# A one-core language-model layer: one-hots and key tiles handed to ScalarE, a search spread over ten experts, and queues reordered around them

## The chip, the cores and the metric

The kernel runs on one core of a Trainium2 chip. The metric is the device time of one execution in microseconds (us), lower is better. The core's engines run side by side, each with its own instruction stream, and meet only at semaphores: TensorE (PE; its weight loads are listed as PEld), VectorE (DVE), ScalarE (ACT), GpSimd (POOL) and SyncE (SP), which here only issues DMAs.

## What is computed

The input is 16 sequences of 512 token ids from a vocabulary of 16. One layer of a language model is applied to them, in three steps:

```python
h = concat(emb_table[ids], upsample(stft_mag(onehot(ids))) @ proj_w + proj_b)   # 16 x 512 x 128
h = h + attn(layernorm(h))   # linear attention, 8 heads of 64
#   q = softmax(q over d) * d**-0.5 ; k = softmax(k over the sequence)
#   out = layernorm((k^T v)^T q @ w_out^T) * gamma
h = h + ffn(layernorm(h))    # 32 experts, each picks its 256 tokens with the largest router probability
#   y[token] += G * (silu(x W_up[group] + b_up) W_down[expert] + b_down)
```

A batch has only 8 x 16 = 128 distinct rows up to position 455 (8 frames of the transform by 16 ids), and 16 more for the last frame. So everything up to the router is computed once per distinct row: 16 tiles of 128 rows, one per batch, and 2 tiles (numbers 16 and 17) that hold the last-frame rows of eight batches each. The softmax of the keys over the sequence becomes a sum over rows weighted with how often each row occurs.

## The kernel before

The program writes out one instruction stream per engine by hand, in one block each, with named semaphores between them; the order in each stream is the order of the code.

- **Front** (0 to about 48 us). TensorE spreads each batch's keys (id plus 16 times the frame) over the partitions with `spread_key(b)` (L704), two PSUM banks (6 and 7) in turn. VectorE compares them with the partition number in `onehots(b)` (L1363), which gives the one-hot matrix `oh` and, by its accumulator, the counts `cnt`. In between the transform is done, and the factors of all projections are computed (L762 to L773), split into three bf16 parts by `first_part`, `second_part` (ScalarE), `remainder` (VectorE) and `third_part` (GpSimd, L585), written to DRAM by `write_tables(g)` (L506) and read back by `read_tables(g)` and `read_slot(j)` on SyncE's queue. After the last one-hots VectorE makes the inverse deviations (L1420), the last frame's one-hots (L1427) and the absent mask (L1434); TensorE turns and spreads these (L790, L794), and VectorE multiplies them into `sels` (L1443).
- **Column maxima of the keys.** For each of 18 tiles TensorE makes 4 products (L804) into bank 5, 6 or 7, and VectorE reduces each 128x512 tile to 4 maxima (L1450; two halves for tiles 16 and 17, L1454). They are negated (L1461), turned and copied by ScalarE (`nm`, L1216), and are added to the keys by a product (L832). The rows `lsh` that select them are turned by TensorE between the key tiles (L812) and copied by ScalarE (L1213).
- **Attention loop** (L893), 20 steps over 18 tiles with `expand_q`, `expand_k`, `expand_u`, `context` and `rows_out` on TensorE.
- **Layer norms, router, table** (135 to 172 us). ScalarE normalizes the 18 tiles (`normed`, L1268), takes the router's exponentials, makes the second bf16 part of `h1` (L1283), and copies the turned probabilities into `pbis` (`turned`, L1246: one large copy and four copies of 32x32). SyncE writes the row table with 18 DMAs (L558, L561).
- **Search of the thresholds.** For each half of the experts (16 each) a threshold is found in 15 rounds: three counts on VectorE (`counts`, L1639), a total on TensorE (`total`, L981), a digit on VectorE (`digits`, L1648). The first half's rounds run alone, and TensorE makes the token rows beside them (`token_rows`, L963), which ScalarE copies (`copied`) into five buffers and SyncE writes out. Then come marks (L1001), ranks (L1014), blocks, and lists of rows and tokens for two experts at a time (`listed`, L1745).
- **Experts** (205 us to the end). GpSimd gathers an expert's rows with two indirect DMAs (L672), TensorE does `gathered`, `up`, `down`, ScalarE the activation, VectorE scales (`scaled`, L1749), and GpSimd adds the rows to the output with two indirect DMAs (L686), at most one expert's scatters in flight. The second half's 15 rounds lie in experts 0 to 7, two per expert: VectorE at L1792 to L1811, TensorE's totals inside `up` (L1093) and at L1142.

`spin(n, bank)` (L699) issues n products whose result nobody reads.

## Time and profile before

| | |
|---|---|
| time, median of 3 runs | 432.39 us (432.31 to 432.82) |
| the profiled execution's own time | 433.43 us |
| its span, first to last instruction | 431.6 us |
| mean granted TensorE clock | 0.854 of full speed |
| PE, PEld busy | 335.4 us, 246.2 us |
| DVE, ACT, POOL busy | 266.6 us, 163.0 us, 236.8 us |

The page's first part gives each engine's busy time over the whole span, its second part the same in 40 slices of 10.8 us; its fourth part follows the work that ended last back to the start. The timeline gives single instructions, and the stretch table gives the busy time of each engine between two points of time. Busy time says little here, since each stage waits for another engine.

### The profile page before, as it was taken

The numbers are of one execution on the slowest core, as the hardware profiler recorded it, in microseconds if no ns is written. First come the engines' busy times: TensorE is split into PE (matmuls) and PEld (weight loads), VectorE is DVE, ScalarE is ACT, GpSimd is POOL, SyncE is SP. The second block draws the span as 40 slices with busy tenths as digits, with TensorE's granted clock in tenths as the row PEclk, the third lists the DMA queues.
The fourth block names the chain that finished last, engine by engine and source line by source line (L and its number), as shares of the span: only waits on it lengthen the run. The fifth ranks groups of instructions, "written<-read, shape, count | busy, mean of one in ns | idle before, by whom it ended". The sixth has DMA issues, their size and how long they took to land.

```text
span 431.6 us, 7381 instructions
## 1 busy us (share of the span) xinstructions
PE 335.4 (78%) x2634; PEld 246.2 (57%) x2634; DVE 266.6 (62%) x920; ACT 163.0 (38%) x323; POOL 236.8 (55%) x223
## 2 busy tenths in 40 slices
PE   7949699999998888888979687886866767656710
PEld 2527267787787645554557475764745655545610
DVE  6789789887878888776896877766132211221000
ACT  4432486555654781232232222333322322222300
POOL 3242085565542200000777777688887788888652
PEclk9975889999999599998985867999688867898875
DMA  6577952000002114840223222323333333333321
GB/s 155 152 241 205 301 194 69 2 0 3 2 2 87 44 32 108 246 148 2 53 38 46 41 43 42 50 34 51 40 49 51 40 48 50 40 49 50 40 22 14
DMA packets 39618, 31.10 MB, mean 72 GB/s; under 512 B 7825, under 2 KB 34871, under 8 KB 39583
## 3 DMA queue, kind: packets, MB, share of 16 engines
q1 hardware_dynamic: 27199, 20.96, 16.6%
q0 software_dynamic: 12384, 9.68, 15.7%
q8 instruction: 21, 0.34, 0.3%
q14 instruction: 14, 0.11, 0.1%
HBM read 18.67 MB, written 11.95 MB: 71 GB/s over the span
## 4 chain that ended last, share of the span: by engine, by line
PE 41%; POOL 18%; DVE 17%; issue 11%; DMA 6%; SPq 3%; ACT 2%; POOLq 0%; DVEq 0%; ACTq 0%
POOL out_dram L686 13%; DVE arB L1630 5%; POOL arC L672 5%; PE ps L864 4%; PE ps L785 4%; PE ps L875 4%; PE ps L1100 4%; PE ps L1110 4%; PE ps L702 4%; PE ps L865 3%; DMA arC<-rows,rowi 3%; DMA out_dram<-arC,toki 3%; SPq L561 3%; PE ps L919 2%; PE ps L988 1%
## 5 line engine op out<-in xcount | busy, mean ns | idle before, releaser
L686 POOL DMA_INDIRECT out_dram<-arC,toki x64 | 103.7, 1621 | 32.3 <-issue 15.5
L672 POOL DMA_INDIRECT arC<-rows,rowi x64 | 65.2, 1020 | 31.8 <-issue 18.0
L1756 DVE TENSOR_SCALAR arC<-ps,arC 128x128 f32<-128x128 f32 x64 | 19.5, 346 | 97.0 <-PE ps L1110 93.4
L1100 PE MATMUL ps<-arC,arA 128*128 128x256 f32 (+1 forms) x192 | 67.5, 493 | 15.0 <-ACT arC L1325 15.0
L1110 PEld LDWEIGHTS ps<-arA,arC 128*128 128x128 f32 (+1 forms) x384 | 64.0, 246 | 5.9 <-issue 3.0
L1110 PE MATMUL ps<-arA,arC 128*128 128x128 f32 (+1 forms) x384 | 62.7, 328 | 0.8 <-DVE arC L1756 0.8
L1333 ACT ACTIVATE arC<-ps,bup 128x256 f32<-128x256 f32 (+1 forms) x96 | 43.1, 472 | 50.2 <-PE ps L1100 49.9
L1100 PEld LDWEIGHTS ps<-arC,arA 128*128 128x128 f32 (+1 forms) x192 | 37.8, 216 | 30.0 <-ACT arC L1325 23.4
L1325 ACT ACTIVATE arC<-ps 128x256 f32<-128x256 f32 x32 | 12.3, 383 | 83.1 <-PE ps L1087 83.1
L1630 DVE SCALAR_TENSOR_TENSOR arB<-arB,cand 128x288 bf16<-128x288 f32 x84 | 39.2, 517 | 1.0
L644 POOL TENSOR_TENSOR arB<-arB,rq 128x512 f32<-128x512 f32 x18 | 18.7, 1042 | 34.4 <-issue 21.6
L1087 PE MATMUL ps<-cf,arC 128*128 128x128 f32 x64 | 14.7, 316 | 26.2 <-DMA arC<-rows,rowi 26.1
L702 PE MATMUL ps<-oh,cb 128*128 128x512 bf16 x108 | 30.5, 417 | 0.0
L864 PE MATMUL ps<-arC 128*64 128x129 f32 x256 | 28.3, 282 | 0.2
L865 PE MATMUL ps<-arC 128*64 128x129 f32 x256 | 27.5, 273 | 0.0
L785 PE MATMUL ps<-arA,cb 120*128 120x512 bf16 (+1 forms) x90 | 24.8, 371 | 1.8 <-DVE arB L1485 1.0
L635 POOL TENSOR_SCALAR arC<-arC,cf 128x512 f32<-128x512 f32 x16 | 25.0, 1563 | 0.0
L1087 PEld LDWEIGHTS ps<-cf,arC 128*128 128x128 f32 x64 | 7.4, 157 | 29.7 <-DMA arC<-rows,rowi 29.1
L988 PEld LDWEIGHTS ps<-part,cf 128*128 128x128 f32 x64 | 10.9, 210 | 22.8 <-DVE arB L1630 22.3
L988 PE MATMUL ps<-part,cf 128*128 128x4 f32 x64 | 12.5, 266 | 12.3 <-DVE arB L1630 12.2
L864 PEld LDWEIGHTS ps<-arC 128*64 128x64 f32 x256 | 17.9, 136 | 6.8 <-issue 6.8
L1235 ACT ACTIVATE arB<-ps 128x512 f32<-128x512 f32 x18 | 10.7, 596 | 28.3 <-PE ps L919 28.3
(280 smaller groups left out, 659.8 us busy)
## 6 DMA issues: line engine op xcount, KB each, us to landing
out_dram<-arC SPq DMA_DIRECT2D x16, 256.0 KB, 2.8
arA<-in_w_up SPq DMA_DIRECT2D x1, 1364.0 KB
arA<-in_w_down SPq DMA_DIRECT2D x1, 1360.0 KB
arA<-factors SPq DMA_DIRECT2D x6, 216.0 KB
rows<-arB SPq DMA_DIRECT2D x1, 1024.0 KB
arC<-rows,rowi POOLq DMA_INDIRECT x64, 2.6
out_dram<-arC,toki POOLq DMA_INDIRECT x64, 3.3
arA<-factors SPq DMA_DIRECT2D x6, 144.0 KB
```

Source lines behind the costliest of these rows:

```text
L635: nc.gpsimd.tensor_scalar(ekm[:, b % 2, :], ekl[:, b // 8, :], cfv("lastsel")[:, b % 8:b % 8 + 1], None, ALU.mult)\
L672: pool.indirect_dma_start(xg[:, e % 4, h, :], None, table, bass.IndirectOffsetOnAxis(ap=rowi[:, 2 * e + h:2 * e + h + 1], axis=0))\
L686: pool.indirect_dma_start(out, bass.IndirectOffsetOnAxis(ap=toki[:, 2 * n + h:2 * n + h + 1], axis=0), eo[:, n % 4, h, :], None, compute_o ...
L702: mm(ps[:, bank, :], left, right, start=True, stop=True)
L785: return mm(o, sel1[0:KS, i % 3, :], rb[:, i // 3, lo_:hi_], start=True, stop=stop)
L864: mm(d, ek[:, b % 2, c], uu[:, b % 2, h, :], start=True, stop=False)
L865: last = mm(d, ekm[:, b % 2, c], uu[:, 2 + b // 8, h, :], start=False, stop=True)
L988: mm(ps[:, TOTALS[h], 0:4], cfv("sameexp"), part, start=True, stop=True).then_inc(total_counts, 1)
L1100: mm(ps[0:n, 1 + k, 0:CAP], wup[:, e // GS, k * P:k * P + n], xgT[:, e % 2, :], start=True, stop=True).then_inc(up_ready, 1)
L1110: last = mm(ps[:, 4, h * P:(h + 1) * P], actT[0:n, e % 2, k, h * P:(h + 1) * P], wdn[0:n, e, k, :], start=k == 0, stop=k == FT - 1)
L1333: A_(actT[0:r, n % 2, k, :], ps[0:r, 1 + k, 0:CAP], ACT.Silu, bias=bup[0:r, k, n // GS:n // GS + 1]).then_inc(hidden_ready, 1)
L1630: return vec.scalar_tensor_tensor(out=junk[j], in0=pbis[h], scalar=threshold, in1=wbis, op0=op, op1=ALU.mult, accum_out=part[:, j:j + 1])
```

## The change

1. **One-hots.** The keys of batches 3 and 4 go to ScalarE: Square(p - key), then Relu(1 - that), with the accumulator as count. The keys' products use banks 2 and 3 as well (`KEY_BANK`), wait for other one-hots (`KEY_FREE`), and are issued earlier; several spins between them go.
2. **Queues.** On SyncE the six `read_slot` pairs come ahead of `write_tables(0)`; on GpSimd two of the seven third parts come behind `wsh`. VectorE waits for that write before the first `q`.
3. **Key tiles.** They are made in the order `TURNS` (0, 6, 7, 1, 8, 9, ...). Every third is reduced by VectorE as before; the ten others are copied by ScalarE to bf16 (`ktb`), and VectorE folds five at a time by three maxima of halves and one reduction (`folded`).
4. **Shift rows.** Their turns come behind the key tiles; the last eight rows are turned and copied between the negated maxima and the first keys. The first key product precedes `expand_q(1)`.
5. **Ahead of the search.** The 32-column tails of the turned probabilities are made by VectorE's transpose in place of eight small copies; ScalarE's square root and exponential table come ahead of the first `normed`; 5 tiles are normalized ahead of the exponential and 13 behind, not 10 and 8; 12 spins, not 18; `third(0, 4)` goes into the first round.
6. **Marks.** ScalarE signals each of its mark copies, so that the scan and most of the ranks wait for one fewer; 2 spins ahead of the ranks, not 5. The gathers wait for the output writes, not the scatters.
7. **Second search.** The rounds lie in experts 0 to 9 (`SPANS`: 2, 1, 2, 1, ... per expert), and the marks, ranks, lists and steps behind them move two or three experts back.

```diff
+        TURNS = [p // 3 if p % 3 == 0 else 5 + 2 * (p // 3) + p % 3 for p in range(B)] + [B, B + 1]
+        COPIED = [p for p in range(B) if p % 3]
+        REDUCED = [p for p in range(NB) if p not in COPIED]
+        KEY_BANK = {0: 6, 1: 7, 2: 6, 3: 2, 4: 3, 5: 7, 6: 6, 7: 7, 8: 6, 9: 2, 10: 3, 11: 7, 12: 6, 13: 7, 14: 6, 15: 7}
+        KEY_FREE = {2: 1, 5: 2, 6: 3, 7: 4, 8: 5, 11: 6, 12: 7, 13: 10, 14: 11, 15: 12}
...
-        SECOND = {10: 3, 12: 4}
-        LISTED = {0: 2, 1: 3, 3: 4, 5: 5, 7: 6, 8: 7, 11: 8} | {e: e // 2 + 3 for e in range(13, E - 6, 2)}
+        SPANS = ((0, 1), (2,), (3, 4), (5,), (6, 7), (8,), (9, 10), (11,), (12, 13), (14,))
+        SECOND = {12: 3, 15: 4}
+        LISTED = {0: 2, 1: 3, 3: 4, 5: 5, 7: 6, 9: 7, 13: 8, 14: 9} | {e: e // 2 + 2 for e in range(16, E - 4, 2)}
...
-            sp.wait_ge(part3_ready, 7)
-            write_tables(0)
             sp.wait_ge(tables_in_dram[2], 2 * 16)
             sp.wait_ge(tables_in_dram[3], 3 * 16)
             for j in SLOTS:
                 read_slot(j)
+            sp.wait_ge(part3_ready, 7)
+            write_tables(0)
             read_tables(0)
...
+            for p, i in enumerate(TURNS):
+                pe.wait_ge(scaled_sel_ready, i // 4 + 1)
+                if p >= 3:
+                    if p - 3 in COPIED:
+                        pe.wait_ge(kt_copied, COPIED.index(p - 3) + 1)
+                    else:
+                        pe.wait_ge(kt_used, REDUCED.index(p - 3) + 1)
...
+            turn_shift(3, B, 2)
+            turn_shift(1, 0, 8)
...
+            expand(ps[:, 2, :], ORDER[0], KC, KC + HD, stop=False)
+            pe.wait_ge(kt_copied, len(COPIED))
+            turn_shift(6, 8, 8)
...
-            spin(18, 6)
+            spin(12, 6)
...
-            spin(5, 4)
+            spin(2, 4)
             ranks(0)
...
+            for q, b in enumerate((3, 4)):
+                act.wait_ge(act_keys_spread, q + 1)
+                A_(key_square[q], ps[:, KEY_BANK[b], :], ACT.Square, scale=-1.0, bias=cfv("pidx")).then_inc(key_squared, 1)
+                act.wait_ge(key_squared, q + 1)
+                A_(oh[:, b, :], key_square[q], ACT.Relu, scale=-1.0, bias=1.0, accum_out=cnt[:, b:b + 1])\
+                    .then_inc(act_onehots_ready, 1)
...
+            for t, p in enumerate(COPIED):
+                act.wait_ge(kt_ready, p + 1)
+                A_(ktb[:, t].rearrange("p j r -> p (j r)"), ps[:, 5 + p % 3, :], ACT.Copy).then_inc(kt_copied, 1)
...
+            shift_rows(3, B, 2, 1)
+            shift_rows(1, 0, 8, 2)
+            act.wait_ge(shift_turned, 3)
             A_(nm, ps[:, 1, :].bitcast(BF16)[0:KR, 0:HD], ACT.Copy).then_inc(shift_ready, 1)
+            shift_rows(6, 8, 8, 4)
...
-            turned(pbis[0], (0, 1), 2)
-            turned(pbis[1], (2, 3), 3)
-            normed(10, NB)
+            for h in range(2):
+                act.wait_ge(pairs_turned, h + 2)
+                A_(pbis[h][:, 0:2 * P], ps[:, 2 * h, 0:2 * P], ACT.Copy).then_inc(pairs_ready, 1)
+            normed(5, NB)
...
+            def folded(t0, t1):
+                dve.wait_ge(kt_copied, t1)
+                for w in (64, 32, 16):
+                    done(vec.tensor_tensor(ktb[:, t0:t1, :, 0:w], ktb[:, t0:t1, :, 0:w], ktb[:, t0:t1, :, w:2 * w], ALU.max))
+                i0 = B - len(COPIED)
+                return vec.tensor_reduce(mx[:, :, i0 + t0:i0 + t1].rearrange("p j t -> p t j"), ktb[:, t0:t1, :, 0:16],
+                                         AX.X, ALU.max)
+            for p, i in enumerate(TURNS):
+                if p in COPIED:
+                    continue
+                if p == B - 1:
+                    folded(0, 5)
+                dve.wait_ge(kt_ready, p + 1)
...
+            done(folded(5, len(COPIED)))
...
+            dve.wait_ge(probs_ready, 2)
+            for h in range(2):
+                vec.transpose(pbis[h][:, 2 * P:BC], pr[:, h, B:NB].rearrange("p i e -> p (i e)")).then_inc(tails_ready, 1)
...
-                if 1 <= e <= 7:
-                    digits(1, 2 * e - 1)
-                if e <= 7:
-                    counts(1, 2 * e)
+                if 1 <= e < len(SPANS):
+                    digits(1, SPANS[e - 1][-1])
+                if e < len(SPANS):
+                    counts(1, SPANS[e][0])
...
+                if e < len(SPANS):
+                    for k in SPANS[e][1:]:
+                        digits(1, k - 1)
+                        counts(1, k)
```

## Rows read from the trace of the kernel before

**Rows 1.** the page, parts 1 and 2: busy us, share, instructions; granted clock

```profile
PE 335.4 (78%) x2634; PEld 246.2 (57%) x2634; DVE 266.6 (62%) x920; ACT 163.0 (38%) x323; POOL 236.8 (55%) x223
...
PEclk9975889999999599998985867999688867898875
```

**Rows 2.** the page, part 4: the chain that ended last, by line

```profile
POOL out_dram L686 13%; DVE arB L1630 5%; POOL arC L672 5%; PE ps L864 4%; PE ps L785 4%; PE ps L875 4%; PE ps L1100 4%; PE ps L1110 4%; PE ps L702 4%; PE ps L865 3%; DMA arC<-rows,rowi 3%; DMA out_dram<-arC,toki 3%; SPq L561 3%; PE ps L919 2%; PE ps L988 1%
```

**Rows 3.** stretch table: us; busy PE, PEld, DVE, ACT, POOL; clock; DMA; GB/s

```profile
50.00:54.00 4.00, 3.22 (x10) 1.21 (x9) 2.33 (x5) 3.92 (x6) 0.52 (x1) 0.50 0.90 294
...
67.00:71.57 4.57, 4.57 (x51) 3.60 (x50) 4.31 (x10) 2.90 (x4) 2.72 (x3) 1.00 0.35 97
```

**Rows 4.** stretches, first scatter to next expert's: experts 2, 3, 8, 12

```profile
230.61:238.15 7.54, 7.17 (x32) 5.71 (x32) 4.68 (x24) 1.66 (x4) 5.29 (x4) 0.53 0.33 53
...
238.15:245.09 6.94, 4.12 (x25) 3.12 (x25) 6.56 (x31) 2.14 (x5) 5.20 (x5) 0.96 0.27 38
...
273.08:280.94 7.86, 6.26 (x105) 5.63 (x106) 5.68 (x17) 3.35 (x9) 5.38 (x5) 1.00 0.33 50
...
301.23:307.65 6.42, 4.61 (x14) 3.54 (x15) 1.46 (x6) 1.80 (x4) 5.20 (x5) 0.60 0.33 46
```

**Rows 5.** GpSimd timeline, scatters: start us, us, instruction, [idle before, releaser]

```profile
217.16 1.78 POOL L686 DMA_INDIRECT out_dram<-arC,toki  x1 [0.95 <-DVE arC L1756]
...
280.94 1.72 POOL L686 DMA_INDIRECT out_dram<-arC,toki  x1 [1.57 <-DMA out_dram<-arC,toki]
```

**Rows 6.** VectorE's timeline: the one-hots and the scales in the front

```profile
17.57 0.75 DVE L1366 TENSOR_SCALAR_CACHE_REDUCE oh<-ps,cf 128x512 bf16<-128x512 f32 x1 [1.86 <-PE ps L710]
...
28.89 0.26 DVE L1420 RECIPROCAL s<-invs 128x18 f32<-128x18 f32 x1
...
30.65 0.18 DVE L1434 TENSOR_SCALAR absent<-cnt 128x18 bf16<-128x18 f32 x1
```

**Rows 7.** stretch table: the microsecond in which the first key tile starts

```profile
33.00:34.00 1.00, 1.00 (x12) 1.00 (x11) 1.00 (x3) 0.47 (x2) 0.70 (x5) 0.50 0.09 23
```

**Rows 8.** timelines of TensorE and ScalarE: products of three key tiles; one copy

```profile
33.60 1.49 PE L804 MATMUL ps<-arC,arA 121*128 121x128 bf16 x12
...
17.25 0.60 ACT L1185 ACTIVATE arB<-ps 128x512 bf16<-128x512 f32 x1 [0.64 <-PE ps L762]
```

**Rows 9.** VectorE's timeline: maxima, and instructions like those of the folds

```profile
29.31 0.68 DVE L1427 SCALAR_TENSOR_TENSOR ohl<-arC,cf 128x448 bf16<-128x448 bf16 x1
...
35.09 6.06 DVE L1450 TENSOR_REDUCE mx<-ps 128x4 f32<-128x512 f32 x10
...
45.66 1.41 DVE L1454 TENSOR_REDUCE mxl<-ps 128x16 f32<-128x256 f32 x4
...
212.21 0.93 DVE L1720 TENSOR_SCALAR arB<-cb,bx 128x256 bf16<-128x256 bf16 x4
```

**Rows 10.** ScalarE's timeline: eight shift rows; the first exponential of the keys

```profile
40.91 1.02 ACT L1213 ACTIVATE lsh<-ps 72x1024 bf16<-72x1024 bf16 x1 [7.43 <-PE ps L812]
...
50.08 0.69 ACT L1223 ACTIVATE arC<-ps,s 128x512 f32<-128x512 f32 x1 [1.22 <-PE ps L832]
```

**Rows 11.** timelines of ScalarE and VectorE: what stands ahead of the search

```profile
152.08 2.11 ACT L1283 ACTIVATE arC<-arB 128x2304 bf16<-128x2304 f32 x1
...
156.68 3.19 ACT L1272 ACTIVATE arB<-arA,nbias,rstd 128x128 f32<-128x128 f32 x8
...
155.79 0.50 DVE L1630 SCALAR_TENSOR_TENSOR arB<-arB,cf 128x288 bf16<-128x288 f32 x1
```

**Rows 12.** timelines of ScalarE and TensorE: sixth copied batch, the product behind

```profile
174.98 0.60 ACT L1293 ACTIVATE arC<-ps 128x512 f32<-128x512 f32 x1 [5.77 <-DMA out_dram<-arC]
...
175.63 0.84 PE L973 MATMUL ps<-arC,oh 128*128 128x128 bf16 x12 [0.64 <-ACT arC L1293]
```

**Rows 13.** timelines of TensorE and VectorE: between the marks and the ranks

```profile
196.93 2.29 PE L702 MATMUL ps<-oh,cb 128*128 128x512 bf16 x5
...
199.90 0.29 DVE L1704 TENSOR_SCALAR arB<-ps 128x128 bf16<-128x128 f32 x1 [1.60 <-PE ps L1031]
```

More of the change, by code:

```diff
@@ L598, in _ @@
             nc.gpsimd.tensor_scalar(rowsq[:, 1], tile2, fm[0:2 * V, 3:4], None, ALU.mult).then_inc(norm_rows, 1)
-            for n in range(7):
+            for n in range(5):
                 third_part(n)
@@ L663, in _ @@
             pool.wait_ge(table_written, 18 * 16)
+            for b in range(5):
+                pool.wait_ge(token_rows_written[b], 16 * len(range(b, B, 5)))
             for n in range(-3, E):
@@ L676, in _ @@
                 if n >= 0:
-                    if n == 0:
-                        for b in range(5):
-                            pool.wait_ge(token_rows_written[b], 16 * len(range(b, B, 5)))
                     pool.wait_ge(eo_ready, n + 1)
@@ L779, in _ @@
             mm(ps[:, 5, 2 * NB + 1:2 * NB + 2], vsel, fm[0:2 * V, 3:4], start=True, stop=True).then_inc(norms_spread, 1)
-            for b in range(12, B):
-                spread_key(b)
+            spread_key(15)
             def expand(o, i, lo_, hi_, stop=True):
@@ L889, in h0_tiles @@
                 last.then_inc(h0_again, 1)
-            pe.wait_ge(shift_ready, 4)
-            expand_k(0)
+            pe.wait_ge(shift_ready, 3)
+            mm(ps[:, 2, :], lsh[:, ORDER[0], :], nm[:, :], start=False, stop=True).then_inc(k_ready, 1)
+            expand_q(1)
             for n in range(NB + 2):
@@ L925, in _, with turn @@
             h0_tiles(4)
-            def turn(tile, banks):
-                c = 2 * P if banks[0] == banks[1] else 0
+            def turn(bank, tile):
                 for k in range(2):
-                    tp(ps[:, banks[0], k * P:(k + 1) * P], tile(8 * k, 8 * k + 8), ident)
-                tp(ps[0:2 * EH, banks[1], c:c + P], tile(B, NB), ident).then_inc(pairs_turned, 1)
+                    last = tp(ps[:, bank, k * P:(k + 1) * P], tile(8 * k, 8 * k + 8), ident)
+                return last
             pe.wait_ge(context_scaled, B)
@@ L1092, in up @@
                 for k in range(FT):
-                    if k == 1 and 2 <= e <= 9:
-                        total(1, 2 * e - 4)
-                    if k == 1 and e == 10:
+                    if k == 1 and 2 <= e < len(SPANS) + 2:
+                        total(1, SPANS[e - 2][0])
+                    if k == 1 and e == len(SPANS) + 2:
                         total(1, ROUNDS)
@@ L1141, in _ @@
                     down(e)
-                if 1 <= e <= 7:
-                    total(1, 2 * e - 1)
-                if e == 8:
+                if 1 <= e <= len(SPANS):
+                    for k in SPANS[e - 1][1:]:
+                        total(1, k)
+                if e == len(SPANS):
                     thresholds(1)
-                if e == 9:
+                if e == len(SPANS) + 1:
                     marks(1)
@@ L1416, in _ @@
             vec.tensor_scalar(lnv, lnv, EPS * EPS, None, ALU.max).then_inc(h0_var, 1)
-            for b in range(13, B):
-                onehots(b)
             dve.wait_ge(s_ready, 1)
@@ L1624, in _ @@
             third(B, 2)
-            third(0, 4)
             dve.wait_ge(diffs_spread, 1)
```

169 lines of the change are left out of this document (90 added, 79 removed).

## The prediction

> **What bounds the kernel now.** I read the page's first two parts to see that no engine is busy throughout: TensorE shows 335.4 us of 431.6 and VectorE 266.6, and the granted clock falls to 5 in slices 4 and 14 [rows 1]. So shares decide nothing, and I went on to the chain that ended last. It has GpSimd's scatters first (13%), then VectorE's counts (5%) and gathers (5%), then TensorE's lines with 4% each [rows 2]. That says four regimes, one after the other. In the front and the key maxima VectorE runs nearly without a pause. The attention loop is TensorE's: one step takes 4.57 us, in which PE is busy for all 4.57 at full clock [rows 3]. The first search is a round trip between VectorE and TensorE. The experts are GpSimd's in the long run, 6.42 us each with PE busy 4.61, but not while the second search runs, where they take 7.54 and 6.94 [rows 4]. The change leaves the attention loop's and the first search's inner steps alone, so each part below is priced by how much sooner the next regime starts.
>
> **One-hots: 2.6 us on VectorE's path.** VectorE makes one one-hot per 0.67 us (0.75 less the overlap with the next instruction), and stood idle for 1.86 us before the one that starts at 17.57, as its keys came behind a factor product [rows 6]. Two one-hots leave, 1.34 us. Keys 7 to 10 are now spread before that product, so four one-hots fill the 1.86. What comes new is some 0.6 us of waits, for ScalarE's first parts and for the square root, that one-hots 13 to 15 had covered. 1.34 + 1.86 - 0.6 = 2.6: the reciprocal that started at 28.89 starts at 26.3, the mask of 30.65 at 28.05 [rows 6]. ScalarE's four new activations of some 0.6 us each [rows 8] with their waits are 2.7 us, in a pause of 3.8 us that it has before the copies of w_vo; they cost nothing.
> The first key tile needs also the keys' table back from DRAM. It would now start at 31.0 in place of 33.60. All traffic ahead had ended when the DMA share fell to 0.09 at 33.0 [rows 7], so that is the latest, and the table's read was issued ahead of most of it; I take no wait, and 1.0 us as the other bound, because VectorE is busy with `sels` until 32.5 anyhow.
>
> **Key tiles: about nothing, after all.** Twelve products of 128x128 take 1.49 us, 0.43 per tile [rows 8]. A bank's turn is product (0.63 until the last one ends), copy or maximum (0.6), and two handovers: 1.35 us per three tiles, against 3 x 0.61 = 1.83 now, where VectorE sets the pace (6.06 us for ten) [rows 9]. But the folds lie behind. With VectorE free at 32.5, its reduction of the 13th tile ends at 38.6. Then come fold one, the 16th tile (0.6), the two last (1.41 for four halves, 1.33 net [rows 9]) and fold two.
> A fold is 1280, 640 and 320 columns of maxima, a reduction of 320 columns and three waits. No row has a maximum of two bf16 tensors. From 0.61 us at 512 columns and 0.35 at 256, a 32-bit column costs 1.02 ns and an instruction 0.09 us; the 16-bit comparison with 0.23 us at 256 costs 0.55 ns per column; the 16-bit operation of two tensors, 0.68 us at 448, costs 1.32 [rows 9]. The reduction is 0.42 in all cases and the waits 0.12. So a fold is 2240 x 0.55 ns + 0.27 + 0.54 = 2.0 us at the low end, 3.1 at the 32-bit rate, 3.8 at the high end. I take 2.0: the fold's operands are dense and 16-bit like the comparison's, while the 448-column operation broadcasts one operand and accumulates. Then the maxima are complete at 38.6 + 2.0 + 0.6 + 1.33 + 2.0 = 44.5, where they were at 47.1: the 2.6 us of the one-hots are kept and nothing is added. At 3.1 they are complete at 46.7, at 3.8 at 48.1.
> The Trainium skill (VectorE: DVE Perf Modes, section "The perf-mode tier table (the rule you actually need)") says that a two-tensor operation reaches twice the speed when all is 16-bit in SBUF, and a reduction never does. By that rule a fold is near my low end; by the 448-column row, which is all 16-bit too, it would be at the high end, so row and rule part here.
>
> **Ramp into attention: +0.4.** Ahead of the first exponential ScalarE now copies eight shift rows, 1.02 us, which it did in an idle time of 7.43 us before [rows 10]. The key product no longer waits for `expand_q(1)`, which gives back about 0.6. Net the first exponential comes 0.4 us later behind the maxima. The moved table write and its new wait on VectorE are covered if it lands by 45, some 6 us after its issue; the slots' reads end by then. The third parts behind `wsh` are covered, as GpSimd is idle there. Front in all: 2.6 - 0.4 = **2.2**, of which I count 2.1 for the rounding of the fold.
>
> **Ahead of the search: 0.55.** The eight tail copies leave, four tiles' normalization moves behind the exponential, and the exponential can start 0.8 us earlier. VectorE's first count, at 155.79, would come 1.4 us earlier less 0.2 for `third(0, 4)` in round one [rows 11]. But most of that is not kept. Round 9's total stands behind the token rows that waited 0.64 us for the sixth copy, and this waited 5.77 us for the first output write, which SyncE issues behind the 18 table writes [rows 12]. These start when the last tile is normalized. ScalarE's sum to there: 5 tiles at 0.40, the exponential at 150.7, 0.6, the copy of 2.11, two copies of 0.38 and 13 tiles at 0.40 (3.19 for eight [rows 11]) end at 159.3; now it is 159.87. So 0.55 is kept, and the rest becomes a longer wait. Bounds: 0.2 if the transposes (two of 32 columns) cost more than a small copy, 1.2 if the write is not the limit. Six fewer spins could lower the clock for a few turns, 0.1 us at most.
>
> **Marks: 1.3.** The five spins end at 199.0, later than all that the ranks need, and VectorE waits 1.60 us for the ranks [rows 13]. With two spins TensorE is free at 197.75; the scan can start 0.35 us earlier, and its last product can start at 198.15, not 199.58. That is 1.4, less 0.1 for a lower clock. The wait for output writes ahead of the first gather costs nothing, as the last is issued at 192.5, ten us before. From there to the first scatter at 217.16 [rows 5] all moves with it.
>
> **Second search: 2.7.** The first scatters of experts 0 and 9 lie 63.78 us apart [rows 5], 7.09 each. At GpSimd's own pace, 6.42 [rows 4], it would be 57.8: 6.0 is the most to be had. Now five of ten experts have one round only. Where the clock was 0.53, PE was busy for 7.17 of 7.54 us; at 0.96 it was 4.12 of 6.94 and VectorE 6.56 [rows 4]. One round less takes 2.1 us from VectorE (three counts of 0.44, a digit, two steps of 0.25), but only the total's 0.3 to 0.45 from TensorE at the lower level. So I take 6.45 for an expert with one round, 6.85 for one with two, 7.4 for the marks (7.86 now [rows 4], with some lead by then), and set eleven intervals against each other: 5 x 6.85 + 5 x 6.45 + 7.4 = 73.9, against 63.78 + 2 x 6.42 = 76.6. That is 2.7. The list of experts 16 and 17 comes two experts later, close to its gather; I count nothing for it.
>
> **The sum.** 2.1 + 0.55 + 1.3 + 2.7 = 6.65. The profiled execution took 433.43 us (431.6 of span); 433.43 - 6.65 = 426.8. The median of the runs is 1.04 lower than that execution: **425.7 us**.
>
> **Rivals.** (a) The folds run at the 32-bit rate: 2 x 1.1 us are lost, 427.9, or 429.3 at 3.8 us each. For it speaks the 448-column row, against it the comparison's. (b) The experts do not get faster, as TensorE at the lower clock sets their time: 2.7 less, 428.4. PE busy 7.17 of 7.54 speaks for it. With (a) as well it is 430.6. (c) The experts run at GpSimd's pace from the start: 6.0 for 2.7, 422.4; the 6.42 at a clock of 0.60 speaks for it [rows 4]. (d) Slower than before: with fewer spins and another ramp TensorE's clock stays at its lower level into the attention loop. In the ramp it is 0.50, and only then full [rows 3]. A step has no idle time, so at half clock it costs up to 4.57 more; two steps are 9.1, and 425.7 + 9.1 = 434.8. It decides from 1.5 steps on. Against it: the ramp's own work hardly changes.
>
> **How the numbers follow.** Forecast 0.44, (a) 0.16, (b) 0.15, both 0.05, (c) 0.12, (d) 0.08. The range goes from 421.8, (c) with the second bound of the search's start, to 430.6. About 0.2% (0.9 us) is what a measurement can tell from no change. Faster: all but (d) and a small part of "both", 0.88; same 0.04; slower 0.08.
>
> **What would show it.** Right: the reciprocal (L1420 in the kernel before) near 26.3; four fold instructions of 0.75, 0.4, 0.25 and 0.4 us; maxima complete near 44.6; a wait of some 1.5 us for the sixth copy; VectorE's wait for the first ranks near zero; scatters of experts 1 to 9 closer than 6.8 us on average. Wrong: a table read that holds up the first key tile, TensorE waiting for ScalarE's key copies beyond 1.35 us per three tiles, a half clock past 60 us, or GpSimd waiting for a list at experts 16 and 17.

## The result, and the profile after

The changed kernel takes 429.58 us (median of 7 runs), the kernel before 432.82 in the same comparison: 0.9921 times, with an interval of 0.9894 to 0.9948. That is 3.4 us of gain where 6.65 was forecast. Two more comparisons of the same pair gave 0.9931 [0.9905, 0.9957] and 0.9903 [0.9869, 0.9938]. The profiled execution took 429.19 us, 4.2 less than the profiled one of before. Some executions of every kernel take 4 to 12 us longer, among them the profiled ones of early_shift, early_no_copies, search_only and no_experts, whose first products come some 9 us later: the ratios leave such executions out, and from the fronts of these four traces only lengths of stretches are read.

The page of the changed kernel, parts 1 and 2 (busy us; granted clock), which answers to [rows 1]:

```profile
PE 326.4 (76%) x2607; PEld 241.3 (56%) x2617; DVE 265.7 (62%) x916; ACT 170.7 (40%) x331; POOL 239.5 (56%) x223
PEclk9976789999999689998998996798988788866875
```

ScalarE's busy time rose by 7.7 us (copies of key tiles and two one-hots), VectorE's fell by 0.9 only: most of what ScalarE took from it came back as folds. The granted clock has its low slices at other places than before; that becomes important below. The chain that ended last [rows 2] is led by GpSimd's scatters as before, now with 15%.

From the two profiled executions, in us. "Forecast" is what the prediction's parts say for the same stretch:

| stretch | before | after | gain | forecast |
|---|---|---|---|---|
| start to the reciprocal | 28.89 | 26.73 | 2.16 | 2.6 |
| start to the maxima | 47.10 | 46.43 | 0.67 | 2.5 |
| start to the first exponential of the keys | 50.08 | 50.08 | 0.00 | 2.1 |
| from there to GpSimd's memset behind the search | 142.05 | 141.71 | 0.34 | 0.55 |
| from there to expert 0's first scatter | 25.03 | 22.84 | 2.19 | 1.3 |
| first scatters, expert 0 to expert 12 | 84.07 | 81.55 | 2.52 | 2.7 |
| expert 12's to expert 31's | 121.06 | 121.79 | -0.73 | 0 |

So the front gave nothing, and the rest looks near the forecast, apart from the marks. The last two rows will not stand so once more traces are taken into account.

VectorE's timeline of the changed kernel in the front (start us, us, instruction, [idle before, releaser]); it answers to [rows 6, 9]:

```profile
26.73 0.27 DVE L1468 RECIPROCAL s<-invs 128x18 f32<-128x18 f32 x1 [0.28 <-ACT invs L1245]
...
27.57 0.68 DVE L1475 SCALAR_TENSOR_TENSOR ohl<-arC,cf 128x448 bf16<-128x448 bf16 x1 [0.36 <-issue]
...
33.68 0.68 DVE L1512 TENSOR_REDUCE mx<-ps 128x4 f32<-128x512 f32 x1
35.13 0.69 DVE L1512 TENSOR_REDUCE mx<-ps 128x4 f32<-128x512 f32 x1 [0.77 <-PE ps L828]
...
40.12 1.70 DVE L1499 TENSOR_TENSOR arC<-arC 128x1280 bf16<-128x1280 bf16 x3
41.85 0.49 DVE L1501 TENSOR_REDUCE mx<-arC 128x20 f32<-128x320 bf16 x1
42.26 0.68 DVE L1512 TENSOR_REDUCE mx<-ps 128x4 f32<-128x512 f32 x1
42.85 1.40 DVE L1516 TENSOR_REDUCE mxl<-ps 128x16 f32<-128x256 f32 x4
44.18 0.81 DVE L1499 TENSOR_TENSOR arC<-arC 128x1280 bf16<-128x1280 bf16 x1
45.02 0.85 DVE L1499 TENSOR_TENSOR arC<-arC 128x640 bf16<-128x640 bf16 x2
45.91 0.49 DVE L1501 TENSOR_REDUCE mx<-arC 128x20 f32<-128x320 bf16 x1
46.43 0.23 DVE L1522 TENSOR_TENSOR mx<-mx,mxl 128x64 f32<-128x64 f32 x1
```

VectorE now takes one tile in three, 0.69 us, and stands idle for 0.77 before the next: 1.46 us per three tiles. A fold is 1.70 + 0.49 us, 2.14 and 2.25 us with its waits.

The ramp that follows, on ScalarE's and TensorE's timelines of the changed kernel; it answers to [rows 10]:

```profile
47.88 0.59 ACT L1267 ACTIVATE nm<-ps 72x512 bf16<-72x512 bf16 x1 [4.72 <-PE ps L877]
48.06 1.06 PE L835 MATMUL ps<-cb,arC 128*72 128x128 bf16 x8
48.92 0.63 PE L925 MATMUL ps<-nm,lsh 72*128 72x512 bf16 x1
49.16 1.02 ACT L1261 ACTIVATE lsh<-ps 72x1024 bf16<-72x1024 bf16 x1 [0.69 <-PE ps L835]
...
50.08 0.67 ACT L1275 ACTIVATE arC<-ps,s 128x512 f32<-128x512 f32 x1
```

TensorE turns eight shift rows and ScalarE copies them between `nm` and the first exponential. From the maxima to that exponential it is 3.65 us, in the first trace of the kernel before 2.98.

Three rows stand for the later parts: the sixth copied batch, the first ranks on VectorE and expert 0's first scatter. They answer to [rows 12], [rows 13] and [rows 5]:

```profile
174.64 0.60 ACT L1344 ACTIVATE arC<-ps 128x512 f32<-128x512 f32 x1 [6.28 <-DMA out_dram<-arC]
...
198.00 0.29 DVE L1772 TENSOR_SCALAR arB<-ps 128x128 bf16<-128x128 f32 x1 [0.33 <-PE ps L1066]
...
214.63 1.62 POOL L702 DMA_INDIRECT out_dram<-arC,toki  x1 [0.30 <-DVE arC L1824]
```

The copy waits 0.51 us longer than before for the output write, so part of what is gained ahead of the search is not kept; VectorE's wait for the ranks fell from 1.60 to 0.33.

### The profile page after: what moved, and what is told of

It is laid out like the page before. It is cut to its first block, busy times and chain, and to the rows that moved or that the text cites. A ratio compares the mean times of both kernels' runs of the same rounds, so it can differ in the third digit from the quotient of the medians.

```text
span 427.4 us, 7357 instructions
## 1 busy us (share of the span) xinstructions
PE 326.4 (76%) x2607; PEld 241.3 (56%) x2617; DVE 265.7 (62%) x916; ACT 170.7 (40%) x331; POOL 239.5 (56%) x223
## 3 DMA queue, kind: packets, MB, share of 16 engines
HBM read 18.67 MB, written 11.95 MB: 72 GB/s over the span
## 4 chain that ended last, share of the span: by engine, by line
PE 37%; POOL 21%; DVE 16%; issue 13%; DMA 6%; ACT 3%; SPq 3%; POOLq 0%; DVEq 0%; ACTq 0%
POOL out_dram L702 15%; POOL arC L691 6%; PE ps L807 4%; PE ps L897 4%; PE ps L908 4%; PE ps L1135 4%; DVE arB L1698 3%; PE ps L898 3%; DMA out_dram<-arC,toki 3%; SPq L576 3%; PE ps L1145 3%; DMA arC<-rows,rowi 2%; PE ps L718 2%; PE ps L953 2%; ACT arB L1323 1%
## 5 line engine op out<-in xcount | busy, mean ns | idle before, releaser
L691 POOL DMA_INDIRECT arC<-rows,rowi x64 | 66.2, 1035 | 30.2 <-issue 18.0
L1145 PEld LDWEIGHTS ps<-arA,arC 128*128 128x128 f32 (+1 forms) x384 | 61.9, 239 | 6.1 <-issue 2.7
L1145 PE MATMUL ps<-arA,arC 128*128 128x128 f32 (+1 forms) x384 | 60.4, 319 | 0.8 <-DVE arC L1824 0.8
L718 PE MATMUL ps<-oh,cb 128*128 128x512 bf16 x91 | 25.7, 409 | 0.8 <-issue 0.4
```

Of the source, the lines that this page charges most:

```text
L691: pool.indirect_dma_start(xg[:, e % 4, h, :], None, table, bass.IndirectOffsetOnAxis(ap=rowi[:, 2 * e + h:2 * e + h + 1], axis=0))\
L718: mm(ps[:, bank, :], left, right, start=True, stop=True)
L1145: last = mm(ps[:, 4, h * P:(h + 1) * P], actT[0:n, e % 2, k, h * P:(h + 1) * P], wdn[0:n, e, k, :], start=k == 0, stop=k == FT - 1)
```

## The experiments

Theory A: what the front gained at the reciprocal was lost again in the key tiles, by the copies and folds themselves, and in the ramp. Rival B: the front is worth 2.1 us and something else took it away. Times of the experiments are given as ratios to the kernel before on the same chip.

### Parts of the change alone

The change's diff falls into separate pieces, so three kernels are the kernel before with some of them. The core of each:

```diff
 front_only: parts 1 to 4 (one-hots, queues, key tiles, shift rows)
+        COPIED = [p for p in range(B) if p % 3]
 search_only: parts 5 and 6
-            spin(5, 4)
+            spin(2, 4)
             ranks(0)
 experts_only: part 7
-        SECOND = {10: 3, 12: 4}
+        SPANS = ((0, 1), (2,), (3, 4), (5,), (6, 7), (8,), (9, 10), (11,), (12, 13), (14,))
+        SECOND = {12: 3, 15: 4}
```

> The kernel before with parts 1 to 4 of the change alone (one-hots, queues, key tiles, shift rows). Theory A, from the two traces: the front gains 2.2 us at the reciprocal and 1.4 at the selections, then loses it again, 0.75 us in the key tiles and folds and 0.7 us in the ramp, where eight shift rows are copied behind the maxima; first key exponential at 50.1 us as in the kernel before, time within 0.6 us of before. Rival B, the working of the prediction: the front is worth 2.1 us and another part of the change took it away; then this kernel is 1.5 to 2.1 us faster than before.

> The kernel before with parts 5 and 6 alone (normalization order, tail columns, fewer spins, order of the ranks' products, waits of the first gather). By the traces: 0.4 to 0.6 us ahead of the search and 1.7 from the last token rows to the first scatter, 2.1 to 2.3 us faster than before (the prediction had 1.85 for both). Rival: the experts give it back, under 1 us faster.

> The kernel before with part 7 alone (the second search's rounds spread over ten experts, lists and seconds moved). If the gain in the experts is its own: 2.0 to 2.7 us faster than before, the first scatters of experts 0 and 12 being 81.5 us apart in place of 84.1. Rival: the gain there came from the higher granted clock, which came from the earlier work; then less than 1 us faster.

A fourth kernel, no_experts, has all but part 7:

> The changed kernel without part 7 (the second search's rounds placed as in the kernel before). If part 7 is worth what the stretch by stretch comparison at like clocks gives (1.7 gained from expert 6 to 9, 0.9 lost from 9 to 12, 0.4 in 0 to 6): 1.0 to 1.3 us slower than the changed kernel. If it is worth the 2.5 that the first two traces show: 2.3 to 2.7 us slower. Rival: no difference, since the experts behind it give it back.

Measured: front_only 0.9946 [0.9924, 0.9967], search_only 0.9944 [0.9926, 0.9962], experts_only 0.9955 [0.9934, 0.9976], no_experts 0.9929 [0.9900, 0.9958]. Each alone is worth 2.0 to 2.4 us; the three ratios multiplied would be 0.9846, or 6.7 us, which is the forecast. Together they give 0.992. Added last, part 7 brings little: no_experts has 0.9929 and the whole change 0.9918 on average, 0.5 us apart with an uncertainty of some 1.5. That rules out the 2.3 to 2.7 of no_experts' expectation, but does not tell the 1.0 to 1.3 from the rival "no difference".

front_only's time spoke for rival B (theory A had less than 0.6 us of gain), its trace for theory A: the first exponential starts at 50.67 us (50.08 before) and expert 0's first scatter at 217.16 us, to the hundredth where it was before. In the trace all its gain lies behind that, from expert 0 to 12, where its code is that of before: 81.36 us for 84.07. So something other than the instructions differs there.

### The clock among the experts

before_again is the kernel before with no edit, after_again and after_third the changed kernel with none.

> The kernel before once more, for a second trace of it. Theory E: the granted clock that the experts get differs between executions of the same code, and the first trace was one with a low clock there (0.67 and 0.76 in experts 0 to 6): then the first scatters of experts 0 and 12 are 81.4 to 84.1 us apart, near 81.4 where the clock of experts 0 to 6 is above 0.8. Rival: 84 us belong to this code whatever the clock; then 83.5 or more also at a higher clock.

> The changed kernel once more, on the same chip as the three beside it, since the start of the kernel differs between executions: the reciprocal of the same code stood at 28.9 and at 29.8 us in two of them. If the first result holds: 0.992 times the kernel before, the stretch from the absent mask to the maxima 17.3 to 17.5 us long and from there to the first key exponential 3.65. Rival: the profiled execution of the changed kernel was an unlucky one in the front; then those two stretches come out under 17 and under 3.3.

> The changed kernel beside it. 0.992 to 0.993 times the kernel before as in the two earlier looks; the rival is a ratio outside 0.990 to 0.996, in which case chips differ in what the change is worth.

The stretch tables, each from the first scatter of an expert to that of the third after it (us; busy PE, PEld, DVE, ACT, POOL; clock; DMA; GB/s). The kernel before (before_again), experts 0 to 9:

```profile
217.99:238.98 20.99, 17.83 (x89) 14.36 (x88) 16.92 (x80) 5.35 (x12) 16.09 (x12) 0.67 0.31 44
238.98:260.35 21.37, 15.08 (x82) 11.58 (x81) 17.76 (x84) 5.70 (x13) 15.78 (x12) 0.84 0.29 40
260.35:281.83 21.48, 17.81 (x169) 14.91 (x170) 15.99 (x65) 6.57 (x16) 15.79 (x12) 0.84 0.31 44
```

front_only, experts 0 to 3: the same instructions at a higher clock:

```profile
217.16:237.00 19.84, 15.73 (x91) 12.29 (x90) 17.99 (x85) 5.94 (x14) 15.98 (x12) 0.83 0.32 43
```

The changed kernel, experts 0 to 3 in the first trace:

```profile
214.63:234.27 19.64, 14.67 (x98) 11.45 (x98) 16.74 (x77) 6.40 (x16) 15.87 (x13) 0.91 0.33 46
```

and experts 0 to 6 in after_third:

```profile
213.83:235.47 21.64, 18.08 (x96) 14.53 (x96) 15.62 (x72) 5.93 (x14) 15.80 (x12) 0.68 0.31 46
235.47:255.18 19.71, 14.73 (x100) 11.58 (x99) 17.63 (x82) 7.03 (x16) 16.05 (x12) 1.00 0.29 41
```

The first three experts of one and the same changed kernel take 19.64 us at a mean clock of 0.91 and 21.64 at 0.68: 2.0 us with no change of the code. The code of before shows a like pair, 20.99 at 0.67 and 19.84 at 0.83. TensorE's busy time is what stretches (14.67 to 18.08 us). The first half of theory E holds, that the clock of the experts differs between executions. The second half was not met: before_again had the low clock again in experts 0 to 3, 84.15 us after 84.07 for experts 0 to 12, and in experts 3 to 6 it took 21.37 us at 0.84, no less than the 21.29 at 0.76 of the first trace. So the mean clock of a stretch does not give its length alone. With the same experts' code front_only had 81.36 and before_late_turns (below) 82.58, so 84 us do not belong to this code.

The timed runs of the kernel before say the same. Of its 67 that count in the comparisons of the experiments, the 23 with a mean clock under 0.86 took 433.5 to 434.7 us (mean 433.9), and the 27 with 0.868 or more 431.2 to 433.3 (mean 432.4). Both profiled executions of before, 433.43 and 434.72 us, are long ones.

What part 7 is worth is better read from all traces than from one pair. Eleven of them run its code and six do not:

| experts | without part 7, mean (from, to) | with it, mean (from, to) | gain |
|---|---|---|---|
| 0 to 3 | 20.9 (19.84, 21.64) | 20.6 (19.64, 21.64) | 0.3 |
| 3 to 6 | 20.8 (20.19, 21.37) | 19.9 (19.69, 20.23) | 1.0 |
| 6 to 9 | 20.9 (20.23, 21.50) | 19.6 (19.32, 19.98) | 1.3 |
| 9 to 12 | 20.2 (19.63, 20.58) | 21.1 (19.76, 21.91) | -0.9 |
| 12 to 31 | 121.5 (121.06, 121.99) | 122.0 (121.31, 122.69) | -0.5 |

From expert 6 to 9 the two groups do not overlap, whatever their clock and their other edits, so the rounds' new places do make these experts faster. From 9 to 12, where the marks of the second search now fall, some is given back, and some behind. Up to expert 12 it is 1.7 us, up to expert 31 it is 1.2, an estimate from these means with an uncertainty of about 1: the single traces of a group lie up to 3 us apart. It fits the 0.5 of the timed pair and the 2.0 of experts_only alike.

### The key tiles without copies

```diff
-        COPIED = [p for p in range(B) if p % 3]
+        COPIED = []
-                if p == B - 1:
-                    folded(0, 5)
-            done(folded(5, len(COPIED)))
```

> The changed kernel, but all sixteen key tiles are reduced by VectorE straight from PSUM, in the same order; ScalarE copies none and the two folds are gone. By the prediction (key tiles: about nothing) the maxima stay at 46.4 us and the time within 0.3 us of the changed kernel. By the two traces (12.7 us from the last selection to the maxima with copies, 12.0 without) they are complete at 45.7 or, at 0.61 us per tile without a break, 45.0: 0.7 to 1.4 us faster than the changed kernel. Rival: the tiles' pace without copies is TensorE's at the lower clock, 1.6 us or more per three, and the maxima come later than 46.4.

> The changed kernel without the key tiles' copies and folds, again, now beside the changed kernel on one chip. Theory A (copies and folds cost 1.74 us in the tiles and 0.7 in the ramp and its clock): 2.2 to 2.9 us faster than the changed kernel beside it. Rival: the 0.979 of the first look was right as it stands, 5 us faster than the changed kernel; then something behind the front gains as well and has to be found in the trace.

Measured: 0.9794 [0.9754, 0.9833] and, on another chip, 0.9826 [0.9782, 0.9870], where after_third beside it had 0.9903. On that chip it is 3.3 us faster than the changed kernel, with an uncertainty of 2.4 from the two intervals. So the changed kernel is better without this part of the change, and the prediction's "about nothing" falls. VectorE's timeline of no_copies:

```profile
34.55 9.65 DVE L1508 TENSOR_REDUCE mx<-ps 128x4 f32<-128x512 f32 x16
44.11 1.40 DVE L1512 TENSOR_REDUCE mxl<-ps 128x16 f32<-128x256 f32 x4
45.55 0.23 DVE L1517 TENSOR_TENSOR mx<-mx,mxl 128x64 f32<-128x64 f32 x1
```

Sixteen reductions follow each other without idle time. From the first to the maxima it is 11.00 us (11.01 in the second trace), with copies 12.75, 12.74 and 12.36 in the three traces of the changed kernel: the copies cost 1.4 to 1.75. The sum by rows: VectorE is spared ten reductions of 0.61, 6.1 us; it pays four idle times of 0.77 for them (3.1) and two folds of 2.2 (4.4), 1.4 us too much. The Trainium skill (VectorE: DVE Perf Modes, "The perf-mode tier table (the rule you actually need)") has a two-tensor operation on 16-bit operands in SBUF at twice the speed and a reduction never: the trace agrees, with 0.81 us for 1280 columns of maxima (0.63 ns each) beside 0.49 us for a reduction of 320 (1.5 ns each, its fixed cost included). So the folds ran nearly as fast as was hoped, and the copies still lose.

A second effect may lie in the ramp. Stretch tables of the changed kernel:

```profile
42.00:47.00 5.00, 0.76 (x5) 0.13 (x2) 4.83 (x14) 1.10 (x2) 0.00 (x0) 1.00 0.49 140
47.00:52.00 5.00, 3.93 (x18) 1.89 (x19) 2.75 (x5) 3.43 (x5) 0.33 (x2) 0.52 0.86 266
```

and of no_copies:

```profile
42.00:47.00 5.00, 4.97 (x35) 3.13 (x36) 4.74 (x13) 1.44 (x3) 0.00 (x0) 0.55 0.64 176
47.00:52.00 5.00, 3.36 (x20) 1.36 (x18) 3.18 (x6) 4.93 (x7) 0.40 (x3) 1.00 0.38 68
52.00:57.00 5.00, 4.22 (x43) 2.58 (x43) 4.10 (x8) 5.00 (x9) 5.00 (x6) 1.00 1.01 374
```

With copies TensorE ends its tiles early and is busy for 0.76 us of five while VectorE folds; then its clock is at 0.52 from 47 to 52 us, close to the lower of its levels (1.2 GHz), and 0.50 in the first steps of the attention loop. In no_copies TensorE is busy to the end and the ramp has nearly the full clock: 2.99 us for 3.65. In no_copies_again the clock came up later (0.84 and 0.81 in the two stretches from 47 us) and the ramp took 3.68; so this gain is not had each time. Nor are these low clocks new: the kernel before has 0.50 from 50 to 54 us too [rows 3], and its ramp depends on the execution as well. Its two traces have 0.98 and 1.00 there and 2.98 us, but experts_only, whose front is that of before, has 0.73 and 3.60 us. The product ahead of the first exponential, in the kernel before and then in experts_only:

```profile
49.66 0.38 PE L832 MATMUL ps<-nm,lsh 72*128 72x512 bf16 x1
...
50.45 0.63 PE L833 MATMUL ps<-nm,lsh 72*128 72x512 bf16 x1
```

The changed kernel's other two traces have ramps of 3.33 and 3.09 us at 0.68 and 0.73. That the copies lower the clock of the ramp is therefore not shown. no_copies_again also lost 1.7 us between the first exponential and the end of the first search, which has a stretch with a clock of 0.66 (172 to 177 us) where no_copies had 1.00. The first exponential starts at 48.54 and 48.30 us, with copies at 50.08, 50.08 and 49.32.

### What the key tiles took before

If copies cost 1.7 us, the kernel before, which has none, should have been nearer to 11 us than to its 12.01. It held TensorE's turns of the shift rows between the tiles. This edit moves them behind:

```diff
 for i in range(NB):
...
-    if i >= 9 and i < 12:
-        for a in range(8 * (i - 9), min(NB, 8 * (i - 8))):
...
+for i in range(9, 12):
+    for a in range(8 * (i - 9), min(NB, 8 * (i - 8))):
...
```

> The kernel before, but TensorE turns the shift rows behind the last key tile and not between tiles 9 and 12. Theory F (the tiles took 12.0 us from first reduction to maxima in the kernel before because VectorE waited behind these turns; without them 16 x 0.61 + 1.33 = 11.1 us, so the change had 1.0 us to gain here without any copy, and the copies cost 1.7 and not 0.7): 11.0 to 11.2 us. The first exponential gains less, 0 to 1.0 us, since the rows are then copied behind the maxima. Rival: the wait of VectorE is TensorE's pace at the lower clock and stays; 11.8 or more.

VectorE's timeline of the kernel before (before_again), then of before_late_turns:

```profile
35.40 6.06 DVE L1450 TENSOR_REDUCE mx<-ps 128x4 f32<-128x512 f32 x10
41.65 0.69 DVE L1450 TENSOR_REDUCE mx<-ps 128x4 f32<-128x512 f32 x1 [0.19 <-PE ps L804]
42.93 3.12 DVE L1450 TENSOR_REDUCE mx<-ps 128x4 f32<-128x512 f32 x5 [0.59 <-PE ps L804]
```

```profile
34.94 9.65 DVE L1449 TENSOR_REDUCE mx<-ps 128x4 f32<-128x512 f32 x16
...
45.94 0.22 DVE L1458 TENSOR_TENSOR mx<-mx,mxl 128x64 f32<-128x64 f32 x1
```

Theory F is confirmed: 11.00 us, where it was 12.01 in both traces of the kernel before. The idle times of 0.19 and 0.59 are gone, and the sixteen reductions take 0.60 each, where tile 11 took 0.69 and the last five 0.62. But the 1.0 us is not had each time either. In experts_only, the same front at another clock (0.72 on average over the tiles, for 0.67 and 0.64), the second idle time is missing and the stretch takes 11.49 us:

```profile
42.28 3.88 DVE L1452 TENSOR_REDUCE mx<-ps 128x4 f32<-128x512 f32 x6 [0.19 <-PE ps L805]
```

So the turns cost 0.5 to 1.0 us, by the execution. In before_late_turns the first exponential comes at 49.96, only 0.1 earlier, since the rows are then copied behind the maxima. Two of its timed runs count, 431.84 and 436.18 us, and give no verdict.

### The pace of the tiles and TensorE's clock

Theory C: the 1.46 us per three tiles is TensorE at the lower clock, after a pause of 5.7 us in which it had nothing to do. Two kernels fill that pause, spins with 14 products and spins_more with 26:

```diff
             spread_key(15)
+            pe.wait_ge(rest_ready, 1)
+            spin(14, 0, oh[:, 0, 0:P])
```

> The changed kernel with 14 extra products of 128x512 on TensorE in its pause of 5.7 us behind the last key of the one-hots. Theory C (the key tiles with copies go at TensorE's pace, and that at the lower clock level because TensorE had nothing to do from 23.9 to 29.6 us): the granted clock in the key tiles is above 0.9, three tiles take 1.1 to 1.25 us in place of 1.46, mask to maxima is 1.0 to 1.8 us shorter. Rival: the pace is that of the handovers between TensorE and ScalarE, or the clock stays low all the same; then the stretch changes by less than 0.4 us.

> The changed kernel with 26 extra products in TensorE's pause, since 14 ran at the full clock, took 3 us and left 2.5 us of pause, and the key tiles had the lower clock all the same. Theory C: with no pause left the granted clock in the key tiles is above 0.9, three tiles take 1.1 to 1.25 us in place of 1.46, and the stretch from the first reduction to the maxima 11.5 to 11.9 us in place of 12.74. Rival: two handovers set the pace; three tiles still take over 1.35 us at the full clock.

Measured: 0.9921 [0.9893, 0.9949] and 0.9927 [0.9903, 0.9951], as without. The stretch table of spins_more (the pause, the selections, the tiles), and TensorE's timeline at the first tiles:

```profile
24.00:29.50 5.50, 5.50 (x26) 2.44 (x25) 4.68 (x17) 1.25 (x4) 5.01 (x11) 1.00 0.93 265
29.50:33.60 4.10, 2.21 (x32) 1.76 (x31) 4.10 (x8) 2.73 (x6) 1.94 (x4) 0.98 0.85 275
33.60:40.00 6.40, 5.76 (x48) 4.69 (x49) 3.33 (x6) 4.27 (x9) 0.00 (x0) 0.50 0.60 166
...
32.48 0.84 PE L830 MATMUL ps<-arC,arA 121*128 121x128 bf16 x12 [1.25 <-DMA arA<-factors]
```

The clock stayed up through the selections and the first twelve products (0.84 us, where they take 1.49 at the lower clock [rows 8]) and fell in the tiles behind, so the later turns say nothing on the pace at the full clock; three tiles took 1.46 again. The pause was not gone either: with the spins the first product waits for the keys' table from DRAM, 1.25 us here and 0.35 in spins. That is the read that the prediction named as a sign of being wrong; in the changed kernel the table is there in time. Another trace shows the pace. VectorE's timeline in after_third:

```profile
36.78 0.69 DVE L1512 TENSOR_REDUCE mx<-ps 128x4 f32<-128x512 f32 x1 [0.77 <-PE ps L828]
38.04 0.69 DVE L1512 TENSOR_REDUCE mx<-ps 128x4 f32<-128x512 f32 x1 [0.57 <-PE ps L828]
```

Its clock was 0.50 from 33.87 to 36.78 and 0.87 on average from there to 39.30, and three tiles went from 1.46 to 1.26 us (the next reduction starts at 39.30). All four turns at 1.26 would save 0.8 of 12.75, which leaves 11.95, still above the 11.00 without copies. So theory C names a part of the cost, and not the one that decides.

### The shift rows ahead of the maxima, and GpSimd later

```diff
             turn_shift(1, 0, 8)
+            turn_shift(2, 8, 8)
...
-            turn_shift(6, 8, 8)
```

with ScalarE's copy of these rows ahead of `nm` (early_shift, and early_no_copies on top of no_copies).

> The changed kernel, but the third group of eight shift rows is turned and copied ahead of the maxima (as the kernel before does), not behind them. Theory A: the key exponential that started at 50.08 us starts at 49.2, and 0.7 to 0.9 us is gained over the changed kernel; the attention loop may gain another 0.2 by a shorter ramp. Rival: something else arrives at 50 us in both kernels (the slots' table, the query half) and the first exponential stays within 0.2 us of 50.08, time unchanged.

> The changed kernel without the key tiles' copies and folds, and with the third group of shift rows turned and copied ahead of the maxima. Without copies the mask-to-maxima stretch is 15.8 us. Theory A (the ramp is serial, the rows are on its path): from the maxima to the first key exponential 2.1 to 2.3 us in place of 3.0, so 0.7 to 0.9 us faster than without copies alone. Rival: TensorE's clock or the first query half sets the ramp, which stays at 2.8 or more.

Of early_shift one run counts, 426.75 us, too few for a verdict; in its trace the maxima and the first exponential are 2.75 us apart for 3.65, the 0.9 of the expectation. early_no_copies: 0.9852 [0.9807, 0.9898], not told apart from no_copies. Its ramp missed: 3.49 us for the 2.1 to 2.3 of theory A, as in the rival (2.8 or more). There `nm` starts 2.42 us behind the maxima, 1.45 in the changed kernel, and ScalarE is still copying rows for 1.81 of these. Then one more edit on top of it:

```diff
             pool.wait_ge(loaded_tables, 48)
+            pool.wait_ge(scaled_sel_ready, 5)
             done(nc.gpsimd.tensor_copy(ivp[:, 0, :], invs))
```

> early_no_copies with one more edit: GpSimd starts the split of the scales and its rows wsh only when VectorE's last selection is made, as it did in the kernel before by chance of its queue. Theory D (GpSimd's work beside VectorE's small instructions stretches them: the mask 0.52 us in place of 0.18, the remainder of 128 columns 0.63 in place of 0.16): these come back to 0.2, and reciprocal to mask is 0.4 us shorter; from reciprocal to last selection 0.4 to 0.9 us are gained. Rival: the same stretching is there without GpSimd, or the shift rows now come late behind it and the gain is lost in the ramp.

VectorE's timeline in the changed kernel, where GpSimd's `wsh` (L635) runs from 28.42 us:

```profile
28.42 1.73 POOL L635 TENSOR_TENSOR arC<-cb,ivp 128x288 bf16<-128x288 bf16 x2
...
28.91 0.52 DVE L1483 TENSOR_SCALAR absent<-cnt 128x18 bf16<-128x18 f32 x1
29.34 0.95 DVE L1454 TENSOR_TENSOR arC<-arC,arB 128x128 f32<-128x128 f32 x2
...
30.22 0.63 DVE L1488 TENSOR_TENSOR sc<-s,cnt 128x18 f32<-128x18 f32 x1
```

and in pool_late, where GpSimd starts at 33.52:

```profile
28.84 0.18 DVE L1483 TENSOR_SCALAR absent<-cnt 128x18 bf16<-128x18 f32 x1
28.92 0.48 DVE L1454 TENSOR_TENSOR arC<-arC,arB 128x128 f32<-128x128 f32 x2
...
29.33 0.16 DVE L1488 TENSOR_TENSOR sc<-s,cnt 128x18 f32<-128x18 f32 x1
```

Theory D holds: 0.52, 0.95 and 0.63 us come back to 0.18, 0.48 and 0.16, and reciprocal to first reduction falls from 6.95 to 6.61 us. The Trainium skill (SBUF — State Buffer, section "SBUF: two separate sides") has a VectorE instruction in a two-port mode or with two inputs in SBUF share a pair of ports with GpSimd's, and whichever starts first holds them for its whole instruction. The direction agrees with these rows for the instructions with two inputs; the mask (L1483) has one and was stretched too, and no run here shows its mode. Each stretched instruction lost 0.24 to 0.47 us, less than the 0.9 of one GpSimd instruction beside it, and no run here shows how long a lock was held. The rest to the 6.20 of before lies ahead of the last frame's one-hots. They start 0.84 us behind the reciprocal in both kernels with the new front, with an idle time of 0.36 that no engine is named for, and 0.42 behind it in the kernel before; from there on pool_late takes as long as the kernel before, 5.77 and 5.78 us. What VectorE waits for in these 0.36 us is open. From the maxima to the first exponential it is 2.72 us, the shortest of all, and that exponential starts at 47.00 us, 3.1 before the changed kernel's. The time is 0.9867 [0.9838, 0.9897], where after_again on the same chip had 0.9931 [0.9905, 0.9957]: 1.3% below the kernel before, and below the changed one by 2.8 us with an uncertainty of 1.7. It isn't told apart from no_copies, whose trace starts the exponential 1.3 to 1.5 us later: what comes behind scatters by more than that.

## Why the prediction was right or wrong

**Key tiles: the step that failed.** The prediction priced them at "about nothing". Its durations were near: folds 2.14 and 2.25 us for 2.0, three tiles 1.46 for 1.35. Four turns at 0.11 more (0.4) and two folds (0.4) are the 0.7 by which the stretch was longer than forecast. Wrong was what they were set against. The 12.0 us of before held 0.5 to 1.0 us of waits behind TensorE's turns; taking the turns out gave that for nothing (before_late_turns), and the copies spent it. Against the 11.0 that the same edit has without copies they cost 1.4 to 1.75 us. Rival (a), folds at the 32-bit rate, was not what happened, although its 427.9 us lies nearer to the result.

**One-hots: right in kind, 2.16 for 2.6.** In the nine undisturbed traces with the front of the change the reciprocal stands at 26.58 to 27.59, in the four with that of before at 28.75 to 29.84. But 0.75 us of it was lost before the first reduction, which the prediction had follow the reciprocal unchanged: 0.34 to GpSimd's `wsh`, which the change lets start earlier beside VectorE's small instructions, and 0.42 ahead of the last frame's one-hots, whose cause is open. The prediction called the third parts behind `wsh` covered, and asked only what GpSimd waits for, not what it does to VectorE.

**Ramp: +0.4 forecast, 0.7 measured in the first pair, and not decided.** The changed kernel took 3.65, 3.33 and 3.09 us, the front of before 2.98, 2.98 and 3.60 (experts_only). The rows' place does count in it, as early_shift's 2.75 shows, but the difference between changed kernel and kernel before is hardly larger than that between executions of one front.

So the front's 2.2 us went in the first pair as 0.4 at the one-hots, 0.75 behind them, 0.7 in the tiles and 0.3 in the ramp.

**Ahead of the search: 0.55, measured 0.34 in the first pair** and 0.7 by after_again. The limit by the output write was read rightly: the sixth copy waits 6.28 us for it, not 5.77. The sign that the prediction named, a wait of some 1.5 us, fits neither the wait nor its growth by 0.51.

**Marks: 1.3, measured 1.9 to 2.2** to the first scatter, a term that was sized too small. The 1.55 up to the first gather answer to it; the other 0.64 come behind the gather, where the scatter waits 0.30 us, not 0.95.

**Second search: 2.7, measured 2.5 in the first pair, in part by luck.** By the means of all traces the rounds' new places are worth 1.7 us up to expert 12. The rest of the agreement comes from the pair itself, whose trace of before is among the long ones: 2.0 us between two traces of the same changed kernel come with the clock. The prediction took each expert's time as fixed by its rounds, and had no term for the 0.9 us that experts 9 to 12 lose. Rival (b), that the experts do not get faster at all, is not borne out either. Alone on the kernel before, part 7 was worth 2.0 us [1.0, 2.9]; why single parts bring 2 us each and three of them 3.5 is open. A higher clock among the experts than before's 0.67, which can be had once only, would fit the traces; that was not tried by itself.

**The expert part behind it** had no term; 0.7 us were lost from expert 12 to 31 in the first pair, 0.3 to 1.6 in other traces with part 7, and 0.5 to 0.9 in front_only, no_experts and search_only, which don't have it. The median was taken 1.04 under the profiled execution for both kernels; the changed kernel's profiled execution was 0.39 under its median. That is 1.4 us of the miss, from executions and not from the code.

## What to carry over

Before work is moved to an idle engine, time the stretch with the moving engine at its own pace and no interruptions: here 16 reductions back to back took 9.65 us, and with the last two tiles 11.00, while the one split with folds that was tried took 12.36 to 12.75. A wait caused by something put between two steps belongs to that something, and taking it out may be the whole gain. Where parts each gain 2 us alone, measure them together before adding them, and take several traces of each kernel before a difference of 2 us in one stretch is read as an effect of the code.

## What the hardware showed unexpectedly

A GpSimd instruction on 128x288 bf16 beside VectorE made a VectorE instruction of 128x18 take 0.52 us for 0.18, and one of 128x128 f32 take about 0.48 for 0.24. A maximum of two bf16 tensors ran at 0.76 ns per column over 1280, 640 and 320 columns with their waits (1.70 us for 2240). TensorE's clock fell to 0.50 in the key tiles also where it had been at 1.00 through the pause and 0.98 through the selections (spins_more; TensorE was busy for 2.21 of 4.10 us there), and the same instructions took 19.64 or 21.64 us in two executions by a mean clock of 0.91 or 0.68.
